# A gated attention and feed-forward block on one core: top-k in two groups of four heads, masks and normalising moved to ScalarE

**Profile.** The page is one execution under the profiler, slowest core; times in us unless marked ns, Lnnn a source line. Parts: engine busy times, 40 slices in busy tenths (PEclk is TensorE's granted clock), DMA queues, the critical chain, the costliest instruction groups (busy, mean ns, idle before and its releaser), DMA issues. The chain is left out here.

```text
span 405.7 us, 8042 instructions
## 1 busy us (share of the span) xinstructions
PE 298.9 (74%) x2228; PEld 257.2 (63%) x2228; DVE 367.3 (91%) x1884; ACT 242.3 (60%) x585; POOL 263.1 (65%) x371
## 2 busy tenths in 40 slices
PE   1455657586869698795978796968879696957994
PEld 0134546476758587684867685867668584946883
DVE  4959697999999999999999999999999999965673
ACT  3765687655567574747485665748474748353234
POOL 6219688666859595968777686959596877616000
PEclk9999995598989989899989799899989899968899
DMA  8950020202011020303020201103030300000001
GB/s 251 256 159 2 1 64 0 63 2 64 2 31 33 0 79 0 78 0 78 2 77 2 75 3 23 56 1 77 0 78 0 78 2 14 2 13 2 13 15 39
DMA packets 26682, 17.55 MB, mean 43 GB/s; under 512 B 3544, under 2 KB 26636, under 8 KB 26639
## 3 DMA queue, kind: packets, MB, share of 16 engines
q1 hardware_dynamic: 26639, 17.05, 15.8%
HBM read 14.95 MB, written 2.10 MB: 42 GB/s over the span
## 5 line engine op out<-in xcount | busy, mean ns | idle before, releaser
L1143 DVE MATCH_REPLACE8 wk<-top,wk 128x154 f32<-128x154 f32 x384 | 113.2, 303 | 0.0
L1137 DVE MAX8 top<-wk 128x8 f32<-128x154 f32 x384 | 91.1, 304 | 0.0
L651 PE MATMUL ps_a<-hid,diag 128*128 128x128 f32 x648 | 89.6, 288 | 0.0
L651 PEld LDWEIGHTS ps_a<-hid,diag 128*128 128x128 f32 x648 | 83.3, 196 | 3.0 <-issue 1.9
L587 PE MATMUL ps_s<-kbd,qT 128*128 128x308 f32 x128 | 50.8, 530 | 15.7 <-ACT qT L917 9.1
L421 POOL TENSOR_SCALAR keep<-wk 128x616 bf16<-128x616 f32 x30 | 52.8, 1759 | 0.0
L874 ACT ACTIVATE ex<-ps_s,negmax 128x154 f32<-128x154 f32 x128 | 47.8, 391 | 0.0
L587 PEld LDWEIGHTS ps_s<-kbd,qT 128*128 128x128 f32 x128 | 27.6, 239 | 28.1 <-issue 15.7
L881 ACT ACTIVATE exT<-ps_b 128x640 f32<-128x640 f32 x31 | 21.8, 703 | 28.2 <-PE ps_b L607 28.2
L1143 DVE MATCH_REPLACE8 wk<-top,wt 128x154 f32<-128x154 f32 x128 | 37.1, 302 | 0.0
L691 PE MATMUL ps_m<-ident_h,xi 128*128 128x128 f16 x32 | 5.4, 262 | 41.7 <-ACT xi L930 41.7
(11 more groups left out here) (158 smaller groups left out, 739.0 us busy)
## 6 DMA issues: line engine op xcount, KB each, us to landing
wt<-in_fside_Bx8xSxS_dram SPq DMA_DIRECT2D x16, 616.0 KB, 4.5
out_dram<-res SPq DMA_DIRECT2D x16, 128.0 KB, 4.4
xs<-in_x_dram SPq DMA_DIRECT2D x1, 1792.0 KB, 9.6
hid<-in_L_ffn_w_dram SPq DMA_DIRECT2D x1, 1024.0 KB, 7.8
hid<-in_L_ffn_w_dram SPq DMA_DIRECT2D x2, 512.0 KB, 8.6
xs<-in_x_dram SPq DMA_DIRECT2D x1, 256.0 KB, 5.6
ctx_main<-in_ctx_dram SPq DMA_DIRECT2D x1, 256.0 KB
gam<-in_L_xattn_gamma_dram SPq DMA_DIRECT2D x1, 128.0 KB, 5.6
```

What stands on the lines that cost most here:

```text
L651: mm = pe.matmul(y_ps(s)[:, c], diag[:, c, k], hid[:, c, ds(col + k, P)], start=False, stop=(k == 2))
L1137: found[h] = step(dve.max(top8[:, h], src[:, u, h]))
L1143: ins = dve.match_replace(wk[:, u, h], top8[:, h], src[:, u, h], KNOCKED)
```

**Starting point.**

| | before |
|---|---|
| time, median of 3 runs | 409.2 us (407.99 to 409.68) |
| the profiled execution: its time, its span | 408.01 us, 405.7 us |
| VectorE (DVE) busy | 367.3 us, 91% |
| TensorE matmuls (PE) busy | 298.9 us, 74% |
| GpSimd (POOL) busy | 263.1 us, 65% |
| ScalarE (ACT) busy | 242.3 us, 60% |
| mean granted TensorE clock | 0.916 of full speed |

**Task.**

```
# x [2,1024,256], ctx [2,154,256], fside [2,8,1024,154]: float32; 8 heads of 32
def _L0_xattn_ref(q, k, v, attention_weight, gamma, beta):
    scores = einsum('bhqd,bhkd->bhqk', qh, kh)
    probs = softmax(scores, axis=-1)
    rank = argsort(argsort(-attention_weight, axis=-1), axis=-1)
    probs = probs * (rank < 32)
    probs = probs / (sum(probs, axis=-1, keepdims=True) + 1e-5)
    out = einsum('bhqk,bhkd->bhqd', probs, vh)      # then heads side by side: [B, S, 256]
    return (out - mean(out)) * rsqrt(var(out) + 1e-5) * gamma + beta

def _L0_ffn_ref(x, w1, conv_w, conv_b, w2):
    h = bit_linear(x, w1)          # rows quantised to int8, weights to -1, 0, 1; 256 -> 1024
    h = depthwise_conv1d(h, conv_w, conv_b)         # 3 taps along the sequence
    h = h * sigmoid(h)
    return bit_linear(h, w2)                        # 1024 -> 256

x = x + tanh(g_xattn) * _L0_xattn_ref(_layernorm(x), ctx, ctx, fside, gamma, beta)
x = x + tanh(g_ffn) * _L0_ffn_ref(_layernorm(x), w1, conv_w, conv_b, w2)
```

**Change tried.** Four things are changed. The four rounds of the top-k are done for heads 0 to 3 and then for heads 4 to 7, not round by round for all eight. The mask is made by ScalarE (a Relu of the scaled weights) in place of GpSimd. Centring of the attention output and normalising before the first product move from VectorE to ScalarE, as a scale and a bias; the bias, minus mean times the inverse deviation, is a new small operation of GpSimd, and so is the product with gamma, which was part of the centring. The denominator's own operation on VectorE is gone: the exponentials' sum goes into a column of `ex_rem`, which meets a value of 1e-5 in `vrem` in the product on TensorE. The orders of ScalarE, GpSimd and TensorE within a round are other ones: the tanh and the copy of the convolution's result move to the next round, and the output of tile i-4 is scaled in the same round.

```diff
+KNOCKED_SCALE = -(2.0 ** -104)
+KNOCKED_UNIT = 2.0 ** 24 - 2.0
...
+                pool.memset(vrem[SLOT * j:SLOT * j + SLOT, :, :, j, DH:VW], RENORM_EPS).then_inc(pool_step, 1)
+                pool.wait_ge(pool_step, 2 * j + 2)
                 pool.memset(vrem[SLOT * j:SLOT * j + REM, :, :, j, DH:VW], 1.0).then_inc(pool_step, 1)
-                pool.wait_ge(pool_step, j + 2)
+                pool.wait_ge(pool_step, 2 * j + 3)
...
+            pool.memset(knocked_col[:], -KNOCKED_UNIT).then_inc(pool_const, 1)
...
+            def make_shift(t, k):
+                pool.wait_ge(rstd_done[k], t + 1)
+                pool.tensor_scalar(mshift[:, k:k + 1], mv[:, k, 0:1], rstd[:, k:k + 1], -1.0, ALU.mult,
+                                   ALU.mult).then_inc(shift_done[k], 1)
...
-                    pool.tensor_scalar(keep[:, heads], wk[:, v, heads], KNOCKED, None,
-                                       ALU.is_equal).then_inc(mask_done, 1)
+                    pool.wait_ge(exp_done, H * t + HG * (g + 1))
                     pool.wait_ge(mask_done, 2 * t + g + 1)
-                    pool.wait_ge(exp_done, H * t + HG * (g + 1))
...
             def add_attention(t):
 
+                pool.wait_ge(att3_done, t + 1)
+                if not first(t):
+                    pool.wait_ge(x1_done, t)
+                pool.tensor_tensor(att2[:], att3[:], gam[:], ALU.mult).then_inc(gam_done, 1)
+                pool.wait_ge(gam_done, t + 1)
                 pool.wait_ge(xb_done, t + 1)
-                pool.wait_ge(att3_done, t + 1)
-                pool.tensor_tensor(xs[:, ds(t, 1)], xs[:, ds(t, 1)], att3[:].unsqueeze(1), ALU.add).then_inc(x1_done, 1)
+                pool.tensor_tensor(xs[:, ds(t, 1)], xs[:, ds(t, 1)], att2[:].unsqueeze(1), ALU.add).then_inc(x1_done, 1)
 
             def add_output(s, v):
...
                 v, t, s, f = 1 - u, i - 1, i - 2, i + 1
                 if live(t):
                     keep_top(t, v)
+                if live(s):
+                    rescale_hid(s)
+                if live(i - LAG_OUT - 1):
+                    add_output(i - LAG_OUT - 1, v)
                 if live(f):
                     mean_root(f)
-                if isinstance(i, int) and i in (1, 2):
+                if i in (1, 2):
                     bias_rest(i - 1)
-                if live(s):
-                    rescale_hid(s)
+                if live(i - LAG_OUT):
+                    twice_silu(i - LAG_OUT)
                 if live(f):
                     make_rstd(f, 0)
                     shift(f)
-                if isinstance(i, int) and i in (1, 2):
+                if i in (1, 2):
                     diagonals(i - 1)
-                if live(i - LAG_OUT):
-                    twice_silu(i - LAG_OUT)
-                if isinstance(i, int) and i == 0:
+                if i == 0:
                     parameters()
                 if live(t):
                     make_rstd(t, 1)
+                    make_shift(t, 1)
                     add_attention(t)
-                if live(f) and not (isinstance(i, int) and i < 1):
+                if live(f) and i > 0:
                     add_beta(f)
-                if live(i - LAG_OUT - 1):
-                    add_output(i - LAG_OUT - 1, v)
                 if live(t):
                     make_rstd(t, 2)
+                    make_shift(t, 2)
                     scale_diagonal(t)
-                if live(i) and not (isinstance(i, int) and i == NT - 1):
-
-                    pool.wait_ge(top_done, 2 * i + 2)
-                    pool.tensor_tensor(turn[:], eps_col[:], eps_col[:], ALU.add).then_inc(turn_done, 1)
...
-            def attention(t, v):
+            def attention(t, v, i=None):
                 exT_turn(t, v, 0)
+                if i is not None and live(i):
+                    scores(i, 1)
                 exT_turn(t, v, 1)
...
             def one(i, u):
                 t, s, y, f, v = i - 1, i - LAG_OUT, i - LAG_OUT + 1, i + 1, 1 - u
                 peeled = isinstance(i, int)
-                if live(i):
+                if i == 0:
                     scores(i, 1)
                 if live(t):
-                    attention(t, v)
+                    attention(t, v, i)
                 if live(y):
                     convolve(y, range(HALF))
                 if live(s):
                     turn_z(s)
                 if live(f):
                     turn_q(f)
-                    scores(f, 0)
-                if peeled and i in (1, 2):
+                    if not live(s):
+                        scores(f, 0)
+                if i in (1, 2):
                     weights_turn(i - 1)
-                if peeled and i == 0:
+                if i == 0:
                     weights_sum(0)
                     weights_sum(1)
                 if live(y):
                     convolve(y, range(HALF, HC))
                 if live(s):
                     turn_zi(s)
+                    second_product(s, t + 1)
+                    if live(f):
+                        scores(f, 0)
                 if live(t):
                     turn_xi(t, s, f)
-                if live(s):
-                    second_product(s, t + 1)
...
+            def mask(t, v, g):
+                heads = slice(HG * g, HG * g + HG)
+                act.wait_ge(top_done, 2 * t + g + 1)
+                if first(t):
+                    act.wait_ge(pool_const, CONSTS)
+                else:
+                    act.wait_ge(keep_done, 2 * t + g - 1)
+                act.activation(keep[:, heads], wk[:, v, heads], ACT.Relu, scale=KNOCKED_SCALE,
+                               bias=knocked_col[:]).then_inc(mask_done, 1)
...
-                        act.wait_ge(o_used, t - 1)
+                    if t == 0 and g == 0 and j == 0:
+                        act.wait_ge(pool_const, CONSTS)
+
                     act.activation(ex[:, u, h, 0:S2], sc_v[:, j // 2, j % 2], ACT.Exp, bias=negmax[:, u, h:h + 1],
-                                   accum_out=zsum[:, u, h:h + 1]).then_inc(exp_done, 1)
+                                   accum_out=ex_rem[:, u, h, REM:REM + 1]).then_inc(exp_done, 1)
...
             def scale_attention(t):
-                act.wait_ge(att2_done, t + 1)
-                act.wait_ge(rstd_done[1], t + 1)
+                act.wait_ge(shift_done[1], t + 1)
                 if not first(t):
-                    act.wait_ge(x1_done, t)
-                act.activation(att3[:], att2[:], ACT.Copy, scale=rstd[:, 1:2]).then_inc(att3_done, 1)
+                    act.wait_ge(gam_done, t)
+                act.activation(att3[:], att[:], ACT.Identity, scale=rstd[:, 1:2],
+                               bias=mshift[:, 1:2]).then_inc(att3_done, 1)
+
+            def normalise(t):
+                act.wait_ge(shift_done[2], t + 1)
+                if not first(t):
+                    act.wait_ge(xi_in, t)
+                    act.wait_ge(xi_done, t)
+                act.activation(xn[:], xs[:, ds(t, 1)].rearrange("p a d -> p (a d)"), ACT.Identity, scale=rstd[:, 2:3],
+                               bias=mshift[:, 2:3]).then_inc(xn_done, 1)
 
...
-                later = live(f) and not (peeled and i < 1)
-                if later:
-                    front_waits(f)
-                if live(i):
-                    exps(i, u, 0)
-                if live(s - 1):
-                    scale_output(s - 1, v)
+                later = live(f) and i > 0
+                if live(t):
+                    mask(t, v, 0)
+                    mask(t, v, 1)
                 if live(t - 1):
                     copy_h(t - 1)
                     copy_scales(t - 1)
-                if peeled and i == 2:
+                if live(i):
+                    exps(i, u, 0)
+                if i == 0:
+                    copy_qT(1)
+                if live(t):
+                    copy_exT(t, 0)
+                if live(s):
+                    half_tanh(s)
+                if live(t):
+                    copy_exT(t, 1)
+                if i == 2:
                     bias_cast(1)
                 if later:
+                    front_waits(f)
                     front_sum(f)
-                if peeled and i == 2:
-                    weights_ratio(1)
-                if live(t):
-                    copy_exT(t, 0)
-                if peeled and i == 2:
-                    weights_round(1)
-                if peeled and i == 0:
-                    copy_qT(1)
-                if peeled and i == 1:
+                if live(s):
+                    copy_y(s)
+                    tanh_and_one(s)
+                if i == 1:
                     weights_ratio(0)
-                if live(t):
-                    copy_exT(t, 1)
-                if later:
-                    front_variance(f)
-                if live(s):
-                    tanh_and_one(s)
                 if live(i):
                     exps(i, u, 1)
-                if peeled and i == 0:
+                if i == 0:
```

(155 more changed lines are left out.)

**Forecast.** VectorE was taken to bound the kernel at 21.9 us a round: 1.0 us saved, 0.5 us given back in waiting, leaving 0.5 us in about 14 rounds, 7 us. Forecast 402 us, from 393 to 412 us.

**After the run.** New time over old: 1.0263, so slower.

| | before | changed |
|---|---|---|
| time, median | 409.29 us (407.99 to 409.68) | 419.44 us (419.32 to 421.13) |
| span of the profiled execution | 405.7 us | 417.5 us |
| VectorE busy | 367.3 us | 356.9 us |
| ScalarE busy | 242.3 us | 272.3 us |
| GpSimd busy | 263.1 us | 227.6 us |

The changed kernel takes 1.0263 times the time of the one before (95% interval 1.0229 to 1.0298). Work left VectorE and GpSimd as foreseen, and the kernel is 10 us slower.

A forecast was written before the change was run, and what follows sets the result against it.

The forecast's parts named there:

- the start, bound by chains across engines: Start and tail of the kernel: chains across engines bound them, so they would hardly change.
- 0.85 us of work: VectorE, each round: centring 475 ns, normalising 412 ns and denominator 145 ns leave, counted as about 0.85 us for overlap.
- 0.15 us of idle time: VectorE, each round: idle time ahead of two removed operations, 0.3 us a round, counted as 0.15 us saved.
- 0.5 us in waiting for ScalarE's normalised row: VectorE, each round: the row, behind tile i-4's quantising, transposes and copy back on ScalarE, comes some 0.5 us late.
- The 2.9 us ahead of the denominator: VectorE idle time over 13 rounds, with 1.2 us ahead of another removed operation: 0.3 us a round.
- The rival named in the prediction: Ahead of VectorE's largest value: tile i-4's chain and the late row cost 1.4 us a round together; kernel takes 415 us.
- The mask on ScalarE: Half the heads: about 0.7 us on ScalarE against 1.76 us on GpSimd, attention output ready before VectorE asks.

**Why the prediction was wrong.**

The prediction was 402 us, 7 us less than before; measured were 419.4 us against 409.3 us, 10 us more. Between the profiled executions, 11.8 us apart, 9.9 us lie in rounds 1 to 3 and 2.2 us in rounds 4 to 14.

**The main cause is the order of one-time work in rounds 1 to 3.** The prediction said that the start, bound by chains across engines, would hardly change. It changed by 9.9 us: from 68.4 to 78.3 us for the three rounds. In the changed kernel VectorE takes the attention output earlier (its first operation on it at 40.6 us in round 1, where it stood at 44.0 us before, behind a wait of 3.1 us). But the next steps, the inverse deviation, the shift, the product with gamma and the sum with the row, then queue on GpSimd behind the building of diagonals for the convolution, 2.75 us, while 1.9 us of rounding of weights stand in front of ScalarE's step (they ended 1.4 us before it could start); and the normalised row queues on ScalarE behind 1.9 us of copies of the turned weights. VectorE, whose own list has top-k work left behind these waits, stood still for 3.41 us (for the sum) and 1.98 us (for the normalised row) in round 1, and for 3.91 and 1.98 us in round 2. The diagonals stood in the same place before and cost nothing: GpSimd had finished them and waited 1.84 us for VectorE's variance. With only that one-time work moved behind the chain, the three rounds took 70.8 us and the kernel 413.0 us (1.0127 times the kernel before, in place of 1.0263): rounds 1 and 2 were as short as before. The 2.4 us left are in round 3, where VectorE waits for the score products and the sum; their cause stays open. A lower granted clock was not what those 7.5 us were: it was 0.77, 0.63 and 0.76 in the three rounds of the changed kernel and 0.76, 0.57 and 0.79 with the work moved. Each engine runs its own stream and meets the others through semaphores alone, as the Trainium skill has it ("Trainium Architecture — The Big Picture", Inside one NeuronCore). The trace agrees: the variance was ready at 42.97 us, and GpSimd took it up at 45.49 us, in the order of its list.

**The saving in an undisturbed round was sized nearly right, with one term misread.** The prediction took 0.85 us of work and 0.15 us of idle time off VectorE and gave back 0.5 us in waiting for ScalarE's normalised row, 0.5 us net. Such a round fell from 21.88 to 21.49 us, 0.4 us net: VectorE had 0.8 us less to do and waited 0.4 us for that row. The idle time was not there to be saved. The 2.9 us ahead of the denominator, which the prediction spread over 13 rounds, were a single wait in round 2, and a steady round of the kernel before had 0.1 us of idle time in all. What the prediction didn't see is that normalising should then have stayed: with it alone back on VectorE an undisturbed round took 21.30 us and the kernel 413.4 us, 1.0135 times the kernel before.

**The second term that was missing is TensorE's clock.** By the prediction a round gets shorter by what leaves VectorE unless a wait replaces it, and the only wait that it priced was the one for the normalised row. Eleven rounds at 21.49 us would have taken 236.4 us, 4.8 us less than before; they took 243.4 us, since six of them lasted 22.3 to 22.9 us. In those the granted clock fell to about 0.5 on the score products (2.0 to 2.3 in place of 1.3 us). The kernel before had such falls as well, a granted clock of 0.93 in its steady rounds, but VectorE asked for the scores later in the round (6.6 us after its start in place of 5.7 us), and only one of its eleven rounds was stretched, by 0.5 us. With extra products in TensorE's gaps the clock was 1.00 in all eleven rounds, all took 21.5 us, and the kernel 411.1 us (1.0076 times the kernel before). Against eleven rounds of 21.49 us the low clock cost 7.0 us. The Trainium skill ("TensorE: Matmul & The Clock Gate", HAM oscillation) tells of kernels whose waits between groups of products send the clock back to half rate again and again; the trace agrees in part: 0.52 was granted behind 2 us in which TensorE was busy for 0.88 us, but TensorE was idle for at most 1.12 us at a time in rounds 4 to 14, and the next round had the same 0.88 us and kept 1.00. What makes the clock fall in one round and not in the next stays open.

**The rival named in the prediction was not what happened, though its 415 us lay nearer.** It was that the tanh, the copy and the product on GpSimd, all in one round ahead of VectorE's largest value for the second quantising, would together with the late normalised row cost 1.4 us a round. VectorE was idle ahead of that largest value for 0.2 us in all from 60 to 345 us, and the late row cost 0.4 us a round. The mask on ScalarE wasn't to blame either: with it back on GpSimd the kernel took 423.6 us.

**What the waits of VectorE don't tell.** Its wait for the scores, 2.35 us in round 1, looks like a loss of its own. With the row maximum 1.2 us later that wait was 0.52 us, the kernel took 420.9 us, and the time had moved to the wait for the sum (3.41 to 4.69 us). What shortened rounds 1 and 2 was a shorter chain outside VectorE, with the one-time work behind it.

With the one-time work behind the chain and normalising back on VectorE the kernel took 409.8 us, as before within the interval (0.9984 to 1.0059). What stays open is the end: the last round with the tail took 67.9 us in the changed kernel and 64.7 us with one-time work of rounds 1 and 2 moved, an edit that does not reach it, while the granted clock there was 0.85 and 0.91. So how much of the changed kernel's 0.7 us there is the change's own is not shown.

**What to carry to other kernels.**

When work leaves the busiest engine, that engine asks sooner for everything that it gets from others; go through the rounds that are unlike the rest (first and last), and look in each other engine's list for what stands in front of the answer, one-time work above all. Price a move off the busiest engine by the wait that replaces it: here an operation of 0.4 us moved away was no gain, since the answer came 0.4 us late. Before an experiment with a wait, ask whether the chain behind it runs through another engine; if so, removing it only moves it.

**What the runs showed of the hardware.**

- 40 products of 128 columns a round, 16.6 us more TensorE time in eleven rounds (195.0 to 211.6 us busy), brought the kernel from 419.4 to 411.1 us, because they held the granted clock at 1.00 in those rounds, where it had averaged 0.96. The ten runs of that kernel lay within 2.1 us, the nineteen of the kernel before, beside them, within 5.2 us.
- A mean granted clock of 0.93 cost the kernel before 0.5 us in eleven rounds, and one of 0.96 cost the changed kernel 7.0 us. The mean does not tell the cost; the slack behind the product that the low clock falls on does. The second score product of round 6 of the kernel before took 2.00 us as well, but it ended 0.7 us before VectorE asked for it:

```profile
144.81 2.00 PE L587 MATMUL ps_s<-kbd,qT 128*128 128x308 f32 x4
...
147.55 0.77 DVE L1127 TENSOR_REDUCE negmax<-ps_s 128x4 f32<-128x616 f32 x1
```

- ScalarE makes a mask of 128x616 from float32 in 0.80 us (1.50 us for two in a row, which overlap a little), GpSimd in 1.76 us.
